# A routed feed-forward layer on one core: blocks of 384 rows become 38 such blocks and then blocks of 256

### What does this kernel compute?

```python
z = einsum('bsi,io->bso', x * (y * scale)[:, None, :], weight) * d[:, None, :]
logits = z @ Wr + br
routed = softmax(logits) on its two largest entries, rescaled to sum 1
h = relu(einsum('bsd,edh->ebsh', z, W1) + b1)
out = x + einsum('bse,ebsd->bsd', routed, einsum('ebsh,ehd->ebsd', h, W2) + b2)
```

### What was edited?

The first 38 blocks (NA) keep 384 rows; the blocks after them have 256 (QB = 2 tiles, `tail` in the code), as many as the rows left need. Segments become three groups of eight (NSEG = 24): early, late whole blocks, small blocks. The tables on VectorE (steps n = 35 to 49) count an expert's block as whole when it lacks under 128 rows, let an expert with at most 128 rows left over give a whole block back where there is one too many, and place the rest in small blocks. That takes 13 operations on 512 elements in place of 7, at steps 41 to 46, 27 on 8 elements (one of them on 88, one a sum over these) at steps 36 to 40 in place of 6, and `past_late` and its sum have 53 x 24 elements, not 51 x 16.

In a small block all tiles are 256 columns wide; the first product rotates over three banks; the second product is three chunks behind; ScalarE makes h_hi of chunks 3, 6 and 7; w_hi of the next block's quarters 0 and 1 come after chunk 5 and after z_hi, and w_lo of them after chunk 6 and after z_lo.

```diff
     TB = Q * P
-    MAXB = (TOPK * T + E * (TB - 1)) // TB
-    NSC = MAXB * Q
+    UNITS = TOPK * T // P
+    QB = 2
+    TBT = QB * P
+    NA = -(-(UNITS - 2 * E) // Q)
+    LEFT = UNITS + E - 1 - Q * NA
+    MAXB = NA + (LEFT + E) // QB
+    NSC = Q * NA + QB * (MAXB - NA)
+    MOVED = (Q - QB) * NA
+    N_SPARE = -(-(NSC + Q) // Q)
+    NHALF = -(-LEFT // QB)
     NJ = -(-T // TB)
     ZW = D + E
     EPS = 1e-8
     LAG = 2
+    LAG_TAIL = 3
     NHP = 3
     NHX = 4
     HP = 2
...
     BG = 512 // P
...
     ACT_HI = (3, 6, 7)
...
+    HPT = 3
     EARLY_ACT = (6, 7)
...
+        def tiles_of(b, tail):
+            return QB * b + MOVED if tail else Q * b
         def by_tile(a):
             return a.rearrange("p e n -> p n e")
...
-            def gather(b):
-                pool.tensor_copy(idx_get[:], idx_all[:, ds(b * Q, Q)]).then_inc(s_idxg, 1)
+            def gather(b, tail=False):
+                tiles = QB if tail else Q
+                pool.tensor_copy(idx_get[:, 0:tiles], idx_all[:, ds(tiles_of(b, tail), tiles)]).then_inc(s_idxg, 1)
                 pool.wait_ge(s_spare, Q * 16)
                 pool.wait_ge(s_idxg, b - 1)
-                for q in range(Q):
+                for q in range(tiles):
                     pool.indirect_dma_start(
...
-            with pool.Fori(N1, n) as b:
+            with pool.Fori(N1, NA) as b:
                 row_free(b)
                 gather(b + 1)
                 y_ready(b - 1)
                 scatter_add(b - 1)
+            row_free(NA)
+            gather(NA + 1, True)
+            y_ready(NA - 1)
+            scatter_add(NA - 1)
+            n = blocks_of(pool)
+            with pool.Fori(NA + 1, n) as b:
...
                                            ACT.Copy, scale=r_cur[:, q:q + 1]).then_inc(s_b2r, 1)
                     if c == 2:
                         weights_hi(b, 3, seg, fresh)
-                    if c == 4:
+                    if c == (5 if tail else 4):
                         weights_hi(b + 1, 0, seg_next, False)
-                    if c == 5:
+                    if c == 5 and not tail:
                         weights_hi(b + 1, 1, seg_next, False)
                     if is_early(b):
                         second_half(b, c)
-                z_hi_of(b + 1, False)
+                z_hi_of(b + 1, False, width)
+                if tail:
+                    weights_hi(b + 1, 1, seg_next, False)
...
             def late_jump(o):
                 last(s_block)
                 signal(dve.tensor_tensor(out=column[o][:], in0=column[o][:], in1=by_expert(jump[:], NT), op=ALU.mult), s_block)
+                last(s_block)
+                signal(dve.tensor_tensor(out=column[o][:], in0=column[o][:], in1=at_first[:], op=ALU.add), s_block)
+            def in_tails(o):
+                signal(dve.scalar_tensor_tensor(out=in_tail, in0=col_i[:], scalar=float(o), in1=by_expert(whole_q[:], NT),
+                                                op0=ALU.add, op1=ALU.is_ge), s_block)
+            def tail_jump(o):
+                last(s_block)
+                signal(dve.tensor_tensor(out=in_tail, in0=in_tail, in1=by_expert(jump_tail[:], NT), op=ALU.mult), s_block)
             def late_column(o):
                 last(s_block)
-                dve.tensor_tensor(out=column[o][:], in0=column[o][:], in1=at_first[:], op=ALU.add).then_inc(s_column, 1)
+                dve.tensor_tensor(out=column[o][:], in0=column[o][:], in1=in_tail, op=ALU.add).then_inc(s_column, 1)
...
+                if n == 41:
                     first_column(1)
-                if n in (39, 42):
-                    beyond(1, (n - 39) // 3)
-                if n in (40, 43):
-                    late_jump((n - 40) // 3)
-                if n in (41, 44):
-                    late_column((n - 41) // 3)
+                    beyond(1, 0)
+                if n == 42:
+                    late_jump(0)
+                    in_tails(0)
+                if n == 43:
+                    tail_jump(0)
+                    late_column(0)
+                if n == 44:
+                    beyond(1, 1)
+                    late_jump(1)
                 if n == 45:
+                    in_tails(1)
+                    tail_jump(1)
+                if n == 46:
+                    late_column(1)
+                if n == 47:
                     signal(dve.tensor_tensor(out=past_late[:], in0=blocks[:].unsqueeze(2).to_broadcast([P, MAXB + 1, NSEG]),
                                              in1=ends[:].unsqueeze(1).to_broadcast([P, MAXB + 1, NSEG]), op=ALU.is_ge), s_block)
                     dve.tensor_copy(blocks_to[:, E:NSEG], ends[:, E:NSEG]).then_inc(s_blocks, 1)
                     dve.tensor_copy(n_blocks[:, 0:1], ends[:, NSEG - 1:NSEG]).then_inc(s_blocks, 1)
                     dve.tensor_scalar(n_blocks[:, 1:2], ends[:, NSEG - 1:NSEG], -1.0, None, ALU.add).then_inc(s_blocks, 1)
...
+            def block_of_dve(b, fresh, tail=False):
+                width = TBT if tail else TB
...
                 if not fresh:
-                    y_of(b - 1)
-                weights_of_block(b, fresh)
+                    y_of(b - 1, s_y, after_tail)
+                weights_of_block(b, fresh, tail)
...
                     if c == (HC - 2 if fresh else 3):
-                        take_weights(b + 1, False)
-                    if c == 4:
+                        take_weights(b + 1, False, tail)
+                    if c == (6 if tail else 4):
                         weights_lo(b + 1, 0)
-                    if c == 5:
+                    if c == 5 and not tail:
                         weights_lo(b + 1, 1)
                     if is_early(b):
                         for t in TURN.get(c, ()):
                             second_half(b * 5 + t)
-                z_lo_of(b + 1)
+                z_lo_of(b + 1, width)
+                if tail:
+                    weights_lo(b + 1, 1)
...
+            with dve.Fori(N1, NA) as b:
+                block_of_dve(b, False)
+            block_of_dve(NA, False, True)
             n = blocks_of(dve)
-            with dve.Fori(N1, n) as b:
-                block_of_dve(b, False)
+            with dve.Fori(NA + 1, n) as b:
+                block_of_dve(b, False, True)
             last_block = last_of(dve)
-            y_of(last_block, s_y_last)
-            dve.wait_ge(s_put, (last_block + 2) * (16 * Q))
+            y_of(last_block, s_y_last, True)
+            dve.wait_ge(s_put, last_block * (16 * QB) + 16 * (Q + MOVED + QB))
...
+            def first_product(b, c, fresh, tail):
+                width, n_h = (TBT, HPT) if tail else (TB, HP)
                 if c % CQ == 0:
                     pe.wait_ge(s_wlo, (b + 1) * NQ + c // CQ + 1)
                 if not (fresh and c < HP):
-                    pe.wait_ge(s_relu, b * HC + c + 1 - HP)
-                hp = h_ps[c % HP][:, 0:TB]
+                    pe.wait_ge(s_relu, b * HC + c + 1 - (back(c, HPT) if tail else HP))
+                hp = h_ps[c % n_h][:, 0:width]
...
+            def second_product(b, c, fresh, tail):
+                tiles = QB if tail else Q
...
-                for q in range(Q):
+                    pe.wait_ge(s_y, tiles_of(b, tail))
+                for q in range(tiles):
...
+            def block_of_pe(b, fresh, tail=False):
+                lag = LAG_TAIL if tail else LAG
                 for c in range(HC):
                     if c == (HC - 1 if fresh else 2):
-                        transpose_z(b + 1)
-                    first_product(b, c, fresh)
-                    if c >= LAG:
-                        second_product(b, c - LAG, fresh)
+                        transpose_z(b + 1, tail)
+                    first_product(b, c, fresh, tail)
+                    if c >= lag:
+                        second_product(b, c - lag, fresh, tail)
                     if is_early(b):
                         second_half(b, c)
-                for c in range(HC - LAG, HC):
-                    second_product(b, c, fresh)
+                for c in range(HC - lag, HC):
+                    second_product(b, c, fresh, tail)
...
+            with pe.Fori(N1, NA) as b:
+                block_of_pe(b, False)
             n = blocks_of(pe)
-            with pe.Fori(N1, n) as b:
-                block_of_pe(b, False)
+            with pe.Fori(NA, n) as b:
+                block_of_pe(b, False, True)
...
```

More of the change, by code:

```diff
@@ L195, in bass_adaln_moe_ffn @@
         jump = sb("jump", [P, E], f32)
+        jump_tail = sb("jump_tail", [P, E], f32)
+        begin = sb("begin", [P, E], f32)
+        left = sb("left", [P, E], f32)
+        give = sb("give", [P, E], f32)
+        given_to = sb("given_to", [P, E], f32)
+        whole_q = sb("whole_q", [P, E], f32)
+        short = sb("short", [P, 1], f32)
         began = sb("began", [P, NQ], f32)
@@ L278, in bass_adaln_moe_ffn @@
         part_ps = [bank[0], bank[1], side, side]
-        h_ps = [bank[i] for i in range(HP)]
+        h_ps = [bank[i] for i in range(HPT)]
```

(30 more changed lines are left out.)

201 lines of the change are left out of this document (131 added, 70 removed).

### What does the profiler show before the change?

The page is one execution under the profiler, slowest core; times in us unless marked ns, Lnnn a source line. Parts: engine busy times, 40 slices in busy tenths (PEclk is TensorE's granted clock), DMA queues, the critical chain, the costliest instruction groups (busy, mean ns, idle before and its releaser), DMA issues.

```text
span 940.3 us, 20878 instructions
## 1 busy us (share of the span) xinstructions
PE 898.5 (96%) x6454; PEld 885.3 (94%) x6454; DVE 737.8 (78%) x1430; ACT 578.2 (61%) x1009; POOL 473.7 (50%) x445
## 2 busy tenths in 40 slices
PE   5985999999999999999999999999999999999995
PEld 5964999999999999999999999999999999999995
DVE  4792788789878877878878878878878878878874
ACT  6765566578876656556556556556556555555562
POOL 6962228454445245545545545545545555555453
PEclk9997999999999999999999999999999999999998
DMA  7793767845345344324334234234234234234222
GB/s 245 271 321 115 272 229 173 272 88 125 84 103 108 65 128 96 85 45 103 79 88 92 49 84 95 46 84 95 49 81 95 51 80 94 51 83 91 51 40 28
DMA packets 52214, 104.24 MB, mean 111 GB/s; under 512 B 7120, under 2 KB 34288, under 8 KB 51536
## 3 DMA queue, kind: packets, MB, share of 16 engines
q0 software_dynamic: 27360, 38.36, 24.2%
q1 hardware_dynamic: 20432, 52.70, 16.8%
q10 hardware_dynamic: 4384, 12.71, 4.0%
HBM read 75.78 MB, written 36.35 MB: 119 GB/s over the span
## 4 chain that ended last, share of the span: by engine, by line
PE 87%; DVE 5%; ACT 3%; issue 2%; DMA 1%; ACTq 1%; POOL 1%; POOLq 0%; SPq 0%; DVEq 0%
PE psum L1513 14%; PE psum L1515 13%; PE psum L1514 13%; PE psum L1528 13%; PE psum L1526 13%; PE psum L1527 13%; PE psum L1492 2%; PE psum L1390 1%; PE psum L1405 1%; PE psum L1406 1%; PE psum L1407 1%; DVE h_lo L1324 1%; DVE w_lo L1272 1%; ACT away L706 1%; ACT x_s L666 1%
## 5 line engine op out<-in xcount | busy, mean ns | idle before, releaser
L827 ACT ACTIVATE h<-psum,b_all 128x384 f32<-128x384 f32 x376 | 217.9, 579 | 278.6 <-PE psum L1515 223.3
L1526 PE MATMUL psum<-w_hi,h_hi 128*128 128x256 f32 x1128 | 318.0, 282 | 1.9 <-DVE h_lo L1324 1.9
L1528 PE MATMUL psum<-w_hi,h_lo 128*128 128x256 f32 x1128 | 318.3, 282 | 0.0
L1527 PE MATMUL psum<-w_lo,h_hi 128*128 128x256 f32 x1128 | 317.8, 282 | 0.0
L1513 PE MATMUL psum<-z_hi,w_hi 128*128 128x384 f32 x752 | 258.2, 343 | 5.9 <-DVE z_lo L1278 5.1
L1272 DVE TENSOR_TENSOR w_lo<-raw,w_hi 128x1024 fp32r<-128x1024 f32 x190 | 232.2, 1223 | 32.3 <-ACT w_hi L758 30.8
L1514 PE MATMUL psum<-z_lo,w_hi 128*128 128x384 f32 x752 | 253.9, 338 | 0.0
L1515 PE MATMUL psum<-z_hi,w_lo 128*128 128x384 f32 x752 | 253.7, 337 | 0.0
L1324 DVE TENSOR_TENSOR h_lo<-h,h_hi 128x384 fp32r<-128x384 f32 x376 | 210.3, 559 | 23.9 <-ACT h L827 11.2
L1526 PEld LDWEIGHTS psum<-w_hi,h_hi 128*128 128x128 f32 x1128 | 212.9, 189 | 2.8 <-DVE h_lo L1324 2.7
L758 ACT ACTIVATE w_hi<-raw 128x1024 fp32r<-128x1024 f32 x190 | 200.5, 1056 | 21.8 <-PE psum L1528 20.9
(11 more groups left out here) (214 smaller groups left out, 741.3 us busy)
## 6 DMA issues: line engine op xcount, KB each, us to landing
raw<-in_experts SPq DMA_DIRECT2D x64, 512.0 KB
x_buf<-in_xT SPq DMA_DIRECT2D x12, 512.0 KB, 9.1
z_rows<-z_all ACTq DMA_DIRECT2D x2, 2112.0 KB
d_rep<-d_rows SPq DMA_DIRECT2D x3, 1056.0 KB, 9.2
z_rows<-z_all SPq DMA_DIRECT2D x1, 2112.0 KB, 8.5
z_rows<-z_once SPq DMA_DIRECT2D x1, 2112.0 KB, 15.9
raw<-in_xT SPq DMA_DIRECT2D x4, 512.0 KB, 9.2
z_row<-z_rows,idx_get POOLq DMA_INDIRECT x99
```

Of the source, the lines that this page charges most:

```text
L827: act.activation(h[c % NHP][:], h_ps[c % HP][:, 0:TB], ACT.Relu, bias=b1_all[:, ds(e, 1), c]).then_inc(s_relu, 1)
L1526: pe.matmul(yp, hi, w2(w_hi, c), start=(c == 0), stop=False)
L1527: pe.matmul(yp, hi, w2(w_lo, c), start=False, stop=False)
L1528: ins = pe.matmul(yp, lo, w2(w_hi, c), start=False, stop=(c == HC - 1))
```

### How long did it take before?

| | |
|---|---|
| timed runs | 940.0, 942.0, 942.99 us; median 942.0 |
| profiled execution | 942.12 us, its span 940.3 us |
| TensorE busy | 898.5 us, 96% of the span |
| VectorE, ScalarE, GpSimd busy | 737.8, 578.2 and 473.7 us |
| granted TensorE clock, mean | 0.986 |
| chain of waits that ended last | 87% TensorE, 5% VectorE, 3% ScalarE |

### Did it help?

Faster: a run takes 4.4% less time than it did.

The changed kernel takes 900.28 us (median of 4 runs, 899.98 to 900.53), the kernel before beside it 941.93 (4 runs): a ratio of 0.956, 95% interval 0.9543 to 0.9576. The forecast was 906, its range 896 to 920. The profiled execution took 899.98 us.

A forecast was written before the change was run, and what follows sets the result against it. TensorE's time alone was taken to bound the kernel, 17.50 us a block. Small blocks, tables, ends and loop entry: 942.1 - 9 x (17.50 - 12.9) + 5.0 - 0.3 + 0.5 = 905.9; forecast 906, range 896 to 920.

The forecast's parts named there:

- Blocks and their durations: Block plan: 47 large blocks become 38 large and 9 small; at 256 columns h_lo 426, h_hi 292, relu 483 ns.
- A small block, 12.9 us: Each block of 256 rows: 11.8 us of TensorE work plus one wait, 12.9 us; bounds 11.8 and 14.0.
- it wants chunk 4 ... TensorE waits to 5.0 or so: 1.1 us: Small block: TensorE wants chunk 4 at 3.95 us but waits for w_lo of quarter 2, 1.1 us.
- up to 0.9 late: chunk 4 waits for w_lo until 1.1 later anyhow, so it costs nothing: Small blocks: gathered rows reach the next block's transposes up to 0.9 us late, hidden by chunk 4's wait; price 0.
- VectorE and ScalarE have over 1 us to give: Small blocks: both engines have over 1 us spare, so chunk 4's wait is paid once a block, not passed on.
- Rival 2 (DMA, 14.0 to 14.8): Small blocks bound by late rows or weights, or by the other engines' present lengths: 14.0 to 14.8 us, 919; chance 0.22.
- Tables, 5.0 us: Added VectorE table operations, 9.0 us queued ahead of h_lo in blocks 7 to 9, cost 0.6, 3.7 and 0.7 us.
- Ends and loops, +0.2: Later y and one scatter fewer at the end, -0.3 us; entering the second loop, +0.5 us.
- so a block costs TensorE's time alone, 17.50 us: Large blocks of 384 rows: TensorE is busy throughout, so each costs 17.50 us.
- no fixed part: TensorE products: 0.46 ns a column at both 256 and 384 columns, with nothing fixed per product.
- rival 1: Nothing waits in the small blocks: 11.8 us each, 896 us in all; chance 0.15.
- Rival 3 (clock): TensorE's clock falls in small blocks: 23.6 us or more each, 1002 us if all nine; chance 0.03.

The follow-up runs named there:

- run 11: run 9 with small-block w_lo of quarter 3 right after chunk 2, ahead of the row-weight copy, and the index table made at block 12's start; 892.17 us.
- run 7: Changed kernel, small blocks reordered: the two moves of run 5, plus w_hi and w_lo of the next block's quarters 0 and 1 earlier; 898.81 us.
- run 5: Changed kernel with, in small blocks, w_lo of quarter 2 after chunk 0 instead of 1 and row weights taken after chunk 2 instead of 3; 903.01 us.
- run 2: Changed kernel with its new small tiles allocated last and 32 bytes of padding, so the large tiles lie as in the kernel before; 906.08 us.
- run 9: Changed kernel with the edits of run 7 and run 8 together; 898.36 us.
- run 12: run 11 with an unused tile of 32 bytes a partition ahead of the large tiles, so some begin at whole multiples of 512 bytes; 897.39 us.
- run 6: Changed kernel with the second product in small blocks two chunks behind instead of three; 900.96 us.
- run 8: Changed kernel with VectorE's table steps 41 to 59 spread over blocks 8, 9 and 10 instead of 8 and 9, all later ones a block later; 901.03 us.
- run 10: Changed kernel with the next block's quarters 0 and 1 converted in small blocks as early as in large ones, after chunks 4 and 5; 907.19 us.

### Why was the prediction right, and where not?

*Blocks and their durations*: 38 and 9, h_hi, h_lo and relu within 11 ns. Shown by the groups.

*A small block, 12.9 us*: measured 13.0. The step "it wants chunk 4 ... TensorE waits to 5.0 or so: 1.1 us" was right in size (0.94 to 0.96) and right for chunk 4, but shown in pure form only in three blocks. In the others the step "up to 0.9 late: chunk 4 waits for w_lo until 1.1 later anyhow, so it costs nothing" applies: the rows are up to 0.8 late (1.6 in the first), and the wait of chunk 4 is then gone or 0.17. The two share one gap, as forecast: 8.2 us of waits in nine blocks. "VectorE and ScalarE have over 1 us to give" was right too: run 11 takes it.

What the prediction missed there: it checked that y and w_lo of quarter 1, put at the end, are in time, but not that y comes 0.9 us after the last product behind that w_lo, and so shifts the chain to w_lo of the next quarter 2. Runs 7 and 11 show it: with w_lo earlier, y starts at once.

The Trainium skill, VectorE: DVE Perf Modes, section on the TRN2 errata, gives 172 cycles and one per element for ScalarE from PSUM, as an estimate 357 ns for 256 elements; the rows have 472, so here the measurement decided rightly. What comes near the page's figure is the distance from such a relu to the next start on ScalarE, 0.37 us.

*Rival 2 (DMA, 14.0 to 14.8)*: no w_hi waits for a load in any trace. One of its signs came, transposes that wait for z_row, in six of nine blocks; but that wait stands in place of chunk 4's and not on top of it, and with the gather asked for earlier (runs 5, 7 and 11) the rows are late by 0.35 us at most outside the first small block. So it is refuted but for that first block, which takes 14.6 us in the changed kernel.

*Tables, 5.0 us*: measured 4.8. From the transposes in block 8 to those in block 9 the changed kernel takes 22.33 us against 18.80, with the 0.14 put back 3.7 as forecast; from block 7 to 8 0.4 instead of 0.6, from 9 to 10 0.9 instead of 0.7. The place was "z_lo ahead of block 9's first product"; the trace has 2.23 us at a second product for h_lo and 0.55 at z_lo. The mechanism, h_lo queued behind the operations and relu behind col_of, is the same: col_of starts at 260.12 after 3.38 us of idle. A slip in the working is small: 21 operations of 0.17 and 0.03 us make 4.2 and not 4.0.

*Ends and loops, +0.2*: y ends 1.65 us after TensorE's last product; forecast was 1.6. On entering the second loop TensorE's starts are 0.38 us apart in place of 0.12 (770.77 to 771.15), so this costs about 0.3 where 0.5 was taken. Small blocks and ends together come to 41.5 against 41.2.

*The missing term*: "so a block costs TensorE's time alone, 17.50 us" was carried over to the 38 large blocks of the changed kernel. They take 17.36, 5.3 us in all, and this is nearly all of the distance between 905.9 and 900.0: run 2 without the shift has 906.1. Where the prediction speaks of "no fixed part" per column, it took the pace as a property of the shape; the runs show that it depends on the place of the tiles too.

*Luck*: that run 2 comes within 0.2 us of the sum is closer than its terms are. A small block without a wait takes 12.0 us (run 11) and not 11.8, its wait is 0.9 us and not 1.1, and the two cancel; the five executions of run 2 reach from 905.1 to 911.1 us. The changed kernel itself was 5.6 us faster than forecast, by a term that the prediction did not have; it lies just under the forecast's own range (901 to 912), and in the whole range because this reaches down to rival 1.

*Rival 3 (clock)*: did not come in the changed kernel. Four other runs show a small piece of it (below).

Open: which rule of place decides. In the kernel before h_hi begins 288 bytes past a multiple of 512; there, after a shift by 512, and at 0 a large block takes 17.50 us, at 480 it takes 17.36. The second products of chunks 2 and 3 differ most; they read weights that were not moved with h that was, but so do those of chunks 0 and 1, which differ by 0.01 only. More places were not tried. Also open is what VectorE's 0.58 us ahead of the row weights are; that they vanish behind a w_lo is shown, and that reading the copy's column number at run time makes them is only a guess.

### What carries over to other kernels?

Before judging a change of a fraction of a per cent, make sure that it doesn't move tiles: allocate new ones last, or compare with an unused tile (it was worth 0.7% here). When a wait moves to another chunk after each mend, look for idle time on the engine waited for rather than conclude that it is full: here VectorE stood still for 0.6 us a block ahead of a short copy, and 4 us of gain (0.5%) stayed hidden through runs 5, 7 and 9, until w_lo was put ahead of it. When a step is moved later, follow its consumers on the slow queues too (the index table and GpSimd's gather).

### What was unexpected of the hardware?

A tile that nothing uses makes the kernel before 0.7% faster by its size alone (942.9 to 935.9 us with 192 bytes, nothing with 512).

The granted clock can fall after a single wait. In run 5 the wait of 2.2 us in block 8 is followed by

```profile
262.00:264.00 2.00, 0.83 (x6) 0.83 (x7) 1.90 (x4) 2.00 (x5) 0.00 (x0) 0.99 0.13 50
264.00:266.00 2.00, 1.78 (x8) 1.52 (x7) 2.00 (x5) 0.28 (x1) 0.00 (x0) 0.50 0.00 0
266.00:268.00 2.00, 2.00 (x10) 2.00 (x9) 0.72 (x3) 0.54 (x2) 1.17 (x1) 0.66 0.00 0
```

and in run 12 the wait of 2.40 us in the first small block by

```profile
788.00:790.00 2.00, 0.95 (x6) 0.95 (x7) 1.46 (x3) 0.74 (x2) 2.00 (x1) 0.72 0.27 92
790.00:792.00 2.00, 2.00 (x11) 2.00 (x11) 0.00 (x0) 0.58 (x2) 1.70 (x2) 0.50 0.92 258
```

Run 6 has a fall after the same wait in block 8, and run 8 one after a wait of 1.74 us for the rows:

```profile
262.00:264.00 2.00, 1.41 (x6) 1.41 (x7) 1.97 (x4) 1.69 (x3) 0.00 (x0) 0.58 0.02 8
802.00:804.00 2.00, 2.00 (x12) 2.00 (x11) 1.07 (x3) 1.10 (x3) 0.80 (x1) 0.50 1.06 304
```

TensorE stands waiting, begins again, and then the clock is 0.50, 1.2 GHz, for some 3 us, in which eleven matmuls take the 2 us that twenty take at 2.4 GHz. The block with run 12's fall takes 13.49 us, the next two 12.11: 1.4 us for one fall. Run 5's makes its block 8 1.1 us longer than that of the changed kernel (23.39 against 22.33).

The length of the wait does not decide it. The wait for h_lo in block 8 is 2.21 to 2.24 us long in six profiled executions (the changed kernel and runs 2, 5, 6, 7 and 10); the clock fell in two, runs 5 and 6, and stayed at 1.00 in four. In run 11 a wait of 2.53 us at run 12's place left it at 1.00 too. The Trainium skill, TensorE: Matmul & The Clock Gate, section on HAM oscillation, describes a kernel whose clock falls at every wait because each burst of products is shorter than the wait for operands behind it, and has the clock stay up where products take far longer than the waits. Here TensorE worked for 12 us or more ahead of each of these four waits, with no wait of over 1 us in between, and still the clock fell four times; what decides it no run here shows.
